# Keep-busy products moved and another order of the four engines' loop bodies in a fused cross-attention and FP4 FFN kernel

**Profiler page.** The page is one execution under the profiler, slowest core; times in us unless marked ns, Lnnn a source line. Parts: engine busy times, 40 slices in busy tenths (PEclk is TensorE's granted clock), DMA queues, the critical chain, the costliest instruction groups (busy, mean ns, idle before and its releaser), DMA issues. The chain is left out here.

```text
span 265.4 us, 9766 instructions
## 1 busy us (share of the span) xinstructions
PE 251.3 (95%) x3455; PEld 199.5 (75%) x3455; DVE 232.2 (87%) x587; ACT 215.6 (81%) x426; POOL 195.7 (74%) x420
## 2 busy tenths in 40 slices
PE   4499997999999999999999999999999999997989
PEld 4498886667777777777777777777777777676789
DVE  5548558999999999999999999999999999868870
ACT  2337679999999999999999999999999998764320
POOL 3635847888888888888888888988888886655000
PEclk9779999999999999999999999999999999999999
DMA  4999000000000000000000000000000000000000
GB/s 117 312 316 294 2 4 1 2 0 2 4 22 2 22 4 22 0 25 4 22 0 22 5 22 1 22 4 23 0 22 4 23 0 23 2 23 0 20 22 22
DMA packets 11583, 9.56 MB, mean 36 GB/s; under 512 B 720, under 2 KB 10768, under 8 KB 11536
## 3 DMA queue, kind: packets, MB, share of 16 engines
q1 hardware_dynamic: 11536, 8.95, 11.4%
HBM read 6.85 MB, written 2.10 MB: 34 GB/s over the span
## 5 line engine op out<-in xcount | busy, mean ns | idle before, releaser
L748 PEld LDWEIGHTS s_ps<-k_rows,q_rows 26*128 26x128 f32 x512 | 33.9, 187 | 21.1 <-ACT k_rows L420 15.6
L738 PE MATMUL rows_ps<-ident_f,q_split 128*128 128x128 f32 x256 | 40.7, 282 | 4.6 <-POOL q_split L335 3.9
L748 PE MATMUL s_ps<-k_rows,q_rows 26*128 26x128 f32 x512 | 42.9, 285 | 1.6 <-ACT k_rows L420 1.2
L656 DVE TENSOR_REDUCE neg_max<-s_ps 128x8 f32<-128x1024 f32 x32 | 39.0, 1217 | 5.9 <-PE s_ps L748 5.9
L752 PE MATMUL st_ps<-qm_rows,k_rows 28*128 28x128 f32 x512 | 42.5, 283 | 0.0
L708 DVE TENSOR_REDUCE neg_max<-s_ps 128x8 f32<-128x1024 f32 x32 | 38.9, 1215 | 1.0 <-PE s_ps L748 1.0
L738 PEld LDWEIGHTS rows_ps<-ident_f,q_split 128*128 128x128 f32 x256 | 28.2, 142 | 10.9 <-issue 6.1
L771 PE MATMUL o_ps<-probs,v_pad 128*32 128x128 f32 x1024 | 34.6, 276 | 0.8 <-ACT probs L454 0.8
L454 ACT ACTIVATE probs<-st_ps 128x1024 f32<-128x1024 f32 x32 | 32.8, 1026 | 2.0 <-PE st_ps L752 1.9
L752 PEld LDWEIGHTS st_ps<-qm_rows,k_rows 28*128 28x128 f32 x512 | 33.5, 185 | 1.2 <-issue 1.2
L526 ACT ACTIVATE probs<-st_ps 128x1024 f32<-128x1024 f32 x32 | 32.8, 1026 | 0.7 <-PE st_ps L752 0.7
(11 more groups left out here) (95 smaller groups left out, 619.1 us busy)
## 6 DMA issues: line engine op xcount, KB each, us to landing
kv_all<-in_ctx_dram SPq DMA_DIRECT2D x1, 3072.0 KB, 19.7
out_dram<-x_all SPq DMA_DIRECT2D x16, 128.0 KB, 1.8
kv_all<-in_ctx_dram SPq DMA_DIRECT2D x1, 768.0 KB, 6.8
x_all<-in_x_dram SPq DMA_DIRECT2D x1, 384.0 KB, 5.0
kv_all<-in_ctx_dram SPq DMA_DIRECT2D x1, 256.0 KB, 3.6
w_raw<-in_L_ffn_w_down_dram SPq DMA_DIRECT2D x1, 176.0 KB, 4.2
x_all<-in_x_dram SPq DMA_DIRECT2D x1, 128.0 KB, 2.1
w_raw<-in_L_ffn_w_gate_dram SPq DMA_DIRECT2D x1, 128.0 KB, 3.4
```

The costliest lines, as they stand in the source:

```text
L656: nc.vector.tensor_reduce(neg_max[:, 0:HC], scores, AX_X, ALU.max, negate=True).then_inc(max_vec[MAX0], 1)
L738: last = nc.tensor.transpose(rows_ps[:, i, :], src[:, 4 * i:4 * i + 4].rearrange("p h s d -> p (h s d)").bitcast(F32), ident_f[:, :])
L748: last_s = nc.tensor.matmul(s_ps[:, e, i, :], q_rows[at, n % 2, i, :], k_rows[at, n % 3, i, :], start=True, stop=True)
```

**Old kernel.**

| what | value |
|---|---|
| median of 3 runs | 267.11 us (266.3 to 267.38) |
| profiled execution: its own time, its span | 267.19 us, 265.4 us |
| busy over the span: TensorE, its weight load, VectorE, ScalarE, GpSimd | 95%, 75%, 87%, 81%, 74% |
| busy from 100 to 140 us: TensorE, VectorE, ScalarE, GpSimd | 40.00, 39.41, 38.96, 35.23 us |
| busy from 140 to 180 us: TensorE, VectorE, ScalarE, GpSimd | 40.00, 39.51, 38.96, 35.27 us |
| granted TensorE clock, 0 to 20 us; later | 0.83; 1.00 |
| first root (GpSimd) | 7.29 for 0.71 us, then slope and shift, 0.20 us each |
| first mask copy of ScalarE into k_split | 7.09 for 0.23 us |
| last down product (6 products) | starts at 258.91 us |
| landing of an output store, median | 1.8 us |

**Computes.**

```python
x = x + xattn(ctx, layernorm(x))        # 16 heads of 8; logits + b, keys past the length masked, softmax
x = x + ffn(layernorm(x))
# ffn: quant() rounds blocks of 16 to FP4 (E2M1) times a scale of absmax / 6
gate = quant(x) @ quant(w_gate).T       # 128 -> 352
y    = quant(x) @ quant(w_up).T
out  = quant(silu(gate) * y) @ quant(w_down).T   # 352 -> 128
```

**Patch.** The diff, cut to its core:

```diff
@@ -208,7 +208,7 @@
 
 
         H_LAG, LN_LAG = 2, 5
-        FIRST_STEP, LAST_STEP = -7, B + 7
+        FIRST_STEP, LAST_STEP = -9, B + 10
 
         def wait(eng, semaphore, count):
...
@@ -607,17 +607,7 @@
                               w_grid[:, :], w_vec, 1, None, (w_abs_done, 1))
 
             def step(t):
-                n = t + 6
-                if here(n):
-
-                    if n == 0:
-                        dve.wait_ge(pool_const, CONSTANTS)
-                    wait(dve, ln1_vec[LN_STATS], n + 1)
-                    wait(dve, shift_pool, n)
-                    nc.vector.bn_aggr(ln_mv[:, LN1, :], ln1_stats[:, :]).then_inc(ln1_vec[LN_AGGR], 1)
-                if n == 0:
-                    masks()
-                n = t + 6
+                n = t + 8
                 if in_norms(n):
 
                     if here(n):
@@ -626,21 +616,42 @@
                         wait(dve, res_vec[LN2_AGGR], n - LN_LAG + 1)
                     wait(dve, root_pool, n)
                     nc.vector.tensor_scalar(ln_var[:, :], ln_mv[:, :, 1], LN_EPS, None, ALU.add).then_inc(eps_vec, 1)
-                n = t
+                if n == 0:
+                    masks()
+                n = t + 9
+                if here(n):
+
+                    if n in FIRST_OF:
+                        dve.wait_ge(x_loaded[FIRST_OF[n]], 16)
+                    wait(dve, ln1_vec[LN_AGGR], n)
+                    nc.vector.bn_stats(ln1_stats[:, :], x_all[:, n, :]).then_inc(ln1_vec[LN_STATS], 1)
+                n = t - 2
+                if here(n):
+
+                    wait(dve, down_done, n + 1)
...
@@ -784,6 +784,8 @@
                     nc.tensor.matmul(s_ps[:, 0, 0, :], ident_b[:, :], ident_b[:, :], start=True, stop=True)
 
             def step(t):
+                if t == -9:
+                    keep_busy(48)
                 if t == 3:
 
                     pe.wait_ge(w_kept, 2)
@@ -797,39 +799,31 @@
                     for c in range(IC):
                         last = nc.tensor.matmul(down_ps, gq_t[:, 1 + c, :], w_down_t[:, c, :], start=(c == 0), stop=(c == IC - 1))
                     last.then_inc(down_done, 1)
-                if t >= B + 0:
+                if B + 0 <= t < B + 5:
                     keep_warm(8)
-                n = t
-                if here(n):
-
-                    wait(pe, nm_pool[NM_L], n + 1)
-                    wait(pe, k_kept, upto(n + 2))
+                n = t + 2
+                if here(n):
+
+                    wait(pe, k_low, n + 1)
+                    wait(pe, k_bias, n + 1)
+                    wait(pe, q_kept, upto(n + 1))
                     if n < 4 or n > B - 5:
-                        wait(pe, q_kept, upto(n + 2))
-                        wait(pe, qm_kept, upto(n))
-                    turn(q_split[:, n % 3], qm_turned)
+                        wait(pe, qm_kept, upto(n - 1))
+                        wait(pe, k_kept, upto(n))
+                    turn(k_split[:, n % 2], k_turned)
                 if -2 <= t < 3:
                     keep_busy(10)
...
-                if t >= B + 0:
+                if B + 0 <= t < B + 5:
...
-                n = t + 2
-                if here(n):
-
-                    wait(pe, q_prep[Q_L], n + 1)
-                    wait(pe, qm_kept, upto(n - 1))
-                    if n < 4 or n > B - 5:
-                        wait(pe, k_kept, upto(n))
-                        wait(pe, q_kept, upto(n))
-                    turn(q_split[:, n % 3], q_turned)
-                if -3 <= t < 3:
-                    keep_busy(10)
...
+                n, m = t + 2, t
+                if here(n):
+
+                    wait(pe, k_kept, n + 1)
+                    wait(pe, q_kept, n + 1)
+                    wait(pe, max_vec[MAX1], n)
+                if here(m):
+                    wait(pe, qm_kept, m + 1)
+                    wait(pe, exp_done[0], m + 1)
+                scores_and_turned(n, m, 0)
+                if -2 <= t < 3:
+                    keep_busy(10)
...
@@ -852,9 +858,45 @@
                     for c in range(0 if here(n) else 1, 1 + IC):
                         last = nc.tensor.transpose(gq_ps[:, c * P:(c + 1) * P], gq[:, c * P:(c + 1) * P], ident_f[:, :])
                     last.then_inc(gq_turned, 1)
-                if t >= B + 0:
+                if B + 0 <= t < B + 5:
                     keep_warm(8)
-                n, m = t + 1, t
+                n = t + 1
+                if here(n):
+
+                    wait(pe, nm_pool[NM_L], n + 1)
+                    wait(pe, k_kept, upto(n + 2))
+                    if n < 4 or n > B - 5:
+                        wait(pe, q_kept, upto(n + 2))
+                        wait(pe, qm_kept, upto(n))
+                    turn(q_split[:, n % 3], qm_turned)
+                if -2 <= t < 2:
+                    keep_busy(10)
+                n = t
+                if here(n):
+
+                    wait(pe, exp_done[1], n + 1)
+                    wait(pe, v_laid, n + 1)
+                    wait(pe, res_vec[O_NORM], n)
+                    weigh(n % 2)
+                if B + 0 <= t < B + 5:
+                    keep_warm(8)
+                n = t - 3
+                if here(n):
+
+                    wait(pe, gq_kept, n + 1)
+                    nc.tensor.matmul(gate_ps[:, 0:I], gq_t[:, 0, :], w_gate_t[:, 0:I], start=True, stop=True).then_inc(gate_done, 1)
+                n = t + 3
+                if here(n):
+
+                    wait(pe, q_prep[Q_L], n + 1)
+                    wait(pe, qm_kept, upto(n - 1))
+                    if n < 4 or n > B - 5:
+                        wait(pe, k_kept, upto(n))
+                        wait(pe, q_kept, upto(n))
+                    turn(q_split[:, n % 3], q_turned)
+                if -2 <= t < 2:
+                    keep_busy(10)
+                n, m = t + 2, t + 1
                 if here(n):
 
                     wait(pe, max_vec[MAX0], n + 1)
...
```

More of the change, by code:

```diff
@@ L330, in step @@
             def step(t):
+                n = t
+                if here(n):
+                    wait(pool, nm_pool[NM_H], n + 1)
+                    nc.gpsimd.tensor_tensor(part(n % 3, 1), nm, part(n % 3, 0).bitcast(F32), ALU.subtract).then_inc(nm_pool[NM_L], 1)
+                n = t + 2
+                if here(n):
+                    wait(pool, q_act, n + 1)
+                    wait(pool, qm_turned, n - 2)
+                    copy(q_split[:, n % 3, :, 0:2, :], times(heads(q_f[:, n % 2, :]), 2)).then_inc(q_prep[Q_H], 1)
+                n = t - 2
+                if here(n):
+                    wait(pool, res_vec[O_NORM], n + 1)
+                    nc.gpsimd.tensor_tensor(x_all[:, n, :], o_norm[:, :], x_all[:, n, :], ALU.add).then_inc(res_vec[O_RES], 1)
+                n = t - 3
+                if 0 <= n < TAIL:
+                    wait(pool, grid_vec[G_INV], n + 1)
+                    wait(pool, grid_vec[G_SHIFTED], n)
+                    nc.gpsimd.tensor_tensor(blocks(g_scaled[:, :]), blocks(g_in[:, :]), each_block(g_inv[:, :]), ALU.mult).then_inc(grid_vec[G_SCALED], 1)
                 n = t + 2
@@ L336, in step @@
                                             ALU.subtract).then_inc(q_prep[Q_L], 1)
-                n = t
+                n = t + 2
                 if here(n):
-                    wait(pool, max_vec[MAX0], n + 1)
-                    wait(pool, max_vec[MAX1], n + 1)
-                    copy(part(n % 3, 0), nm).then_inc(nm_pool[NM_H], 1)
-                n = t
-                if here(n):
-                    wait(pool, nm_pool[NM_H], n + 1)
-                    nc.gpsimd.tensor_tensor(part(n % 3, 1), nm, part(n % 3, 0).bitcast(F32), ALU.subtract).then_inc(nm_pool[NM_L], 1)
+                    wait(pool, k_high, n + 1)
+                    nc.gpsimd.tensor_tensor(k_split[:, n % 2, :, 1, :], heads(kv_all[:, n, 0:U]), k_split[:, n % 2, :, 0, :].bitcast(F32),
+                                            ALU.subtract).then_inc(k_low, 1)
                 n = t + 3
@@ L353, in step @@
                     nc.gpsimd.tensor_tensor(ln_pow[:, :], ln_var[:, :], half_neg[:, :].broadcast_to((P, 2)), ALU.pow).then_inc(root_pool, 1)
+                n = t + 1
+                if here(n):
+                    if n == 0:
+                        pool.wait_ge(vec_const, VEC_CONSTANTS)
+                    if n in FIRST_OF:
+                        pool.wait_ge(kv_loaded[FIRST_OF[n]], 16)
+                    wait(pool, pv_done, n - 1)
+                    copy(v_places(n % 2)[:, :, :, :, 0:DH],
+                         kv_all[:, n, U:2 * U].rearrange("p (i e c d) -> p i e c d", i=PC, e=2, c=CH)).then_inc(v_laid, 1)
                 n = t + 3
@@ L382, in step @@
                 if here(n):
-                    if n == 0:
[L385 to L391, removed]
-                if here(n):
[L394 to L397, removed]
-                if here(n):
[L400 to L413, removed]
+                    wait(pool, max_vec[MAX0], n + 1)
```

(87 more changed lines are left out.)

93 lines of the change are left out of this document (30 added, 63 removed).

**Estimate beforehand.** The prediction took VectorE to bound the kernel from 60 to 220 us and latency the ends. From 267.1 us it took 2 us for the tail and 2 for the head, gave a little back: 263.5 us, range 260.0 to 268.0.

**After the run.** Slower: a run takes 1.3% more time than it did.

The kernel after took 270.76 us (median of 4 runs, 270.60 to 271.21) beside 266.71 us of the kernel before on the same chip. The estimated ratio is 1.0133, with a 95% interval of 1.0099 to 1.0167; the quotient of the two medians alone is 1.015. The span of the profiled execution went from 265.4 to 268.8 us, 3.4 us more.

What follows compares the result with a forecast made beforehand.

Steps and rivals of the forecast that it cites:

- The steady part: From 60 to 220 us, VectorE-bound: no VectorE instruction dropped or shortened, so change counted as zero, plus or minus 2 us.
- The price of the dependent neighbours: On VectorE, second layer norm's statistics, aggregate and epsilon now back to back: may cost up to 0.1 us a step.
- The rival: Steady loop: TensorE waits for the second exponential, pushing VectorE's step by 0.2 us; about 269.5 us; chance of slower 0.16.
- The head: Start of kernel: earlier epsilon and removed keep-busy products start first scores about 3.5 us earlier; 2 us taken as gain.
- The tail: End of kernel: without 96 keep-warm products the last store ends the chain, near 262.5 us; about 2 us less.
- a little back: In the tail, a small unsized loss because up comes a turn of the loop later.

**Why the prediction was wrong.**

The prediction was 263.5 us, in a range of 260.0 to 268.0 us, with a chance of 0.67 for faster; the kernel took 270.76 us. **The main cause: in the new order VectorE's unchanged seventeen instructions take 6.86 us a step even where VectorE waits for nobody, against a whole step of 6.66 us before, and TensorE's longer wait for the second exponential adds 0.07 us. So the steady step went from 6.66 to 6.94 us. That is 6.53 us over the 23 steps from batch 8 to batch 31, against 5.60 us that the two ends gave back; the other 2.51 us are a longer drain.**

**The steady part, counted as zero, plus or minus 2 us: the step that failed.** The prediction said that VectorE sets the step, being busy 39.51 of 40 us, that none of its instructions is dropped or shortened, and that a new order can therefore change little; it allowed a pair of dependent neighbours up to 0.1 us. Two things were wrong in it. VectorE did not alone set the step: it waited about 0.1 us in every step for ScalarE's absolute values, which in the busy share is an idle 0.04 us, since its neighbouring instructions overlap. And the same instructions did not take the same time in another order. The table takes VectorE's step apart; a wait is the time by which a distance between two starts (behind epsilon in the first row, behind the second maximum in the others) is longer than where nothing is waited for.

| kernel | step, us | VectorE waiting | VectorE's own instructions |
|---|---|---|---|
| before | 6.66 | about 0.1, for ScalarE's absolute values | about 6.55 |
| before, with the layer-norm order of the change | 6.66 | none seen | 6.66 |
| after | 6.94 | 0.07, for TensorE's up product | 6.87 |
| after, second exponential halved | 6.87 | 0.01 | 6.86 |
| after, layer-norm order of before | 6.87 | 0.15 | 6.72 |
| after, both of these edits | 6.77 | 0.05 | 6.72 |
| after, GpSimd's low part of the keys moved behind the root | 6.90 | 0.11 | 6.79 |
| the same, second exponential halved | 6.81 | 0.03 | 6.78 |

- VectorE's own instructions: 6.87 instead of about 6.55 us. Of the 0.3 us, 0.20 is epsilon (the addition of a constant to the variances), beside which a GpSimd instruction runs: the next instruction starts 0.27 us behind it instead of 0.08. About 0.1 us is the dependent neighbours of the layer norm. With the layer-norm instructions put back as they were, VectorE's own part fell to 6.72 us and the kernel took 269.1 us, with a step of 6.87 us, since VectorE then waited longer for TensorE.
- TensorE: between the start of the turned scores and the weighing there were 1.90 us of products (scores 0.60, down 0.77, turn qm 0.53); now there are 1.62 us (0.60, 0.49, 0.53), and the exponential's way takes 1.82. The weighing waits 0.20 us more in each step. With the second exponential halved this wait was gone, the step fell by only 0.07 us, from 6.86 and 7.02 by turns to a level 6.86, and the kernel took 268.0 us.
- With both edits the step was 6.77 us and the time 266.2 us, so 0.17 of the 0.28 us are shown to be these two together.

The other 0.11 us are placed but not tested. By the table 0.05 of them is what VectorE still waits for TensorE, and 0.06 its own 6.72 us against the old step. The largest distance that grew in these 6.72 us is that from the scale to the inverse, which depends on it: 0.21 us, where before another instruction stood between the two, starting 0.12 us behind the scale. Halving the copy of the turned keys on top changed nothing (266.2 us, 6.77 us), so it is not that copy.

**The price of the dependent neighbours, up to 0.1 us a step: right in size, but weighed without what stood beside it.** The statistics, aggregate and epsilon of the second layer norm back to back, put alone into the kernel before, lengthened VectorE's own part by about 0.1 us and the step by nothing (6.664 beside 6.660 us, 267.9 beside 267.7 us): VectorE had that much in hand. In the changed kernel it had nothing in hand, and a second price came on top that the prediction did not have. Epsilon lasted 0.36 us instead of 0.17, and ended 0.03 us behind the GpSimd instruction that ran beside it. With that instruction moved away epsilon took 0.17 us again and the step fell by 0.04 to 0.06 us, to 269.7 us in all; more was not won, as the moved instruction ran into others and TensorE's wait stayed. The Trainium skill, page "SBUF — State Buffer", section "Who interferes with whom", says that VectorE and GpSimd share a pair of SBUF ports, that it is held for a whole instruction, and that a tensor_scalar can be one that needs it while the other blocks. The trace agrees for epsilon, a tensor_scalar; which mode it ran in no run here shows.

**The rival had a true step and a number that came close partly by luck.** It said that TensorE would wait for the second exponential because only two short groups stand between its scores and the weighing, that this would push the step by 0.2 us, and that the time would be 269.5 us. The wait came, and grew by just 0.20 us a step. But it was not paid in full: without it the step is 0.07 us shorter and the time 2.7 us. Most of the longer step is VectorE's own, which the rival did not have, and 2.51 us of the time are the drain. It was given a chance of 0.16.

**The head, 2 us: nearly right in the sum, otherwise in its parts.** Epsilon ran at 3.43 instead of 6.98 us and the normalized query at 7.29 instead of 8.60 (1.3 us, where 1.2 was forecast), held by ScalarE's mask copy as foretold. The first scores came at 11.60 instead of 15.28 us (3.7, where 3.5 was forecast), and of this 2.6 us were left at batch 8. The forecast had put the rest of the 3.5 us down to 20 keep-busy products of 2.34 us. From the first query turn to the first key turn only 1.60 us were won (1.44 instead of 3.04), as the key turn now waited for ScalarE's copy. Another 0.75 us came between the key turn and the scores (1.31 instead of 2.06) from products that ran faster. Before, TensorE was idle from 6.3 to 10.2 us, and the granted clock was 0.50 (1.2 GHz) from 10 to 16 us: that is also the clock at which the 20 products took 2.34 us (at 1.00, 20 of them take 1.29 us in the kernel after). After, TensorE was idle for 0.6 us there and the clock stayed at 1.00 (2.4 GHz). The first query turn took 0.66 instead of 1.12 us. The prediction had no term for the clock. What the 18 more keep-busy products at the very start gave to that was not taken apart.

**The tail, 2 us: the removed products gave more, and the drain took it back.** The prediction's own rows put the end at about 262.5 us in a span of 265.4, which is 2.9 us less, and it took 2. The end now comes 3.5 us behind the start of the last down product instead of 6.5. With only the keep-warm products ended early the kernel before took 264.6 us instead of 267.7, 3.1 us less. The prediction gave "a little back", about 0.4 us, for up being a turn later. The drain from the first maximum of the last batch to its down product grew by 2.51 us, from 34.74 to 37.25. That is no matter of the longer step: with a step of 6.77 us it still took 37.06 us. In the steady part the way of one batch from its first maximum to its down product grew from 44.7 us, 6.7 steps, to 51.7 us, 7.4 steps: first maximum and output of one batch stood 7 loop turns apart before (offsets +4 and -3), and stand 9 apart now (+7 and -2), partly made up by their places in the body. The pipeline is deeper, and the drain is where that is paid. No run changed the offsets alone.

**What to carry to other kernels.**

A busy share of 98% does not say that an engine sets the step. Look in every engine for an instruction that starts just behind the same foreign instruction in every step: this one waits, and its engine has time in hand. Then add up each engine's distances from start to start where nothing is waited for, in the new order too; equal instructions in another order took 0.3 us more of 6.6 here. A wait that a new order creates is worth what is left when it is removed (0.07 us a step for a wait of 0.20), not its own length. In a software pipeline, count for each result the products that cover the way to its consumer, and the loop turns between a batch's first and last instruction, since these are paid again in the drain. Keep-warm products behind the last useful product can be dropped at once (3.1 us here); such a gain should be made by itself and not together with a reordering that hides it.

**What the runs showed of the hardware beside this.**

- VectorE and GpSimd lengthened each other by turns. Epsilon took 0.36, 0.22 or 0.17 us according to when the GpSimd instruction beside it ended, and when that instruction was moved, it lasted 0.51 to 0.77 instead of 0.45 us itself and VectorE's rounding 0.74 instead of 0.65.
- On VectorE, in the layer-norm instructions, the next one started 0.23 to 0.32 us behind a statistics or aggregate instruction whose result it needed, and 0.09 to 0.20 us behind one whose result it did not need.
- In-order queues amplify a delay: moving one 0.77 us block so that 0.54 us of wait appeared made the step 1.77 us longer (6.66 to 8.43), while VectorE, which runs its body in order, waited 1.8 us a step for TensorE.
- A step can come by turns without two engines being at their limit by turns: 6.86 and 7.02 us in the changed kernel, where VectorE waited 0.13 us in every second step. It was level only when VectorE had no wait left; with the layer-norm order put back it was still 6.77 and 6.94 us.
